# Layer 1 of a cross-interaction network: products of four selected lists in place of products with one base list

## The edit

The base list and six partner lists are replaced by four lists A, B, C, D of 128 fields each; the six chunks are the products AB, AC, AD, BC, BD, CD. ScalarE copies A, B and C from PSUM to SBUF, and D is read from PSUM. A fixed table says which field each row has in each list, so that every pair of two different fields occurs in a chunk (a pair's weight is set at its first occurrence, the others are zero). The 39 squares are made from rows 0 to 116 of list A in a seventh, fp32r pass with three terms (`sq`, `zsq`), which is now the last of a block; for block 0 it is issued after the third chunk of block 1. List D of block 0 is selected after the first chunk. GpSimd casts the matrix of D and symmetrises the weights in six parts in place of four. ScalarE's order of copies, of `w1h` parts and of `x1h` changes; the second `x1h` goes behind step (0, 6) of layer 2. The load of `xcol` goes ahead of the last four parts of w1. The first column sum is one step later.

The diff, cut to its core:

```diff
-FULL = 6
+LISTS = 4
+A, B_, C, D_ = range(LISTS)
+FACTORS = [(A, B_), (A, C), (A, D_), (B_, C), (B_, D_), (C, D_)]
+FULL = len(FACTORS)
 PT = FULL + 1
-RES = FULL
-RES_ROW = 32
-RES_TERMS = 3
-RES_PAIRS = F * (F + 1) // 2 - FULL * P
-RES_ROWS = (RES_TERMS - 1) * RES_ROW + RES_PAIRS
+SQ = FULL
+SQ_LOW_AT = 64
+SQ_ROWS = 117
 BW = N // 2
 NB = N // BW
 HEADS = 4
 HW = N // HEADS
 REST_ROW = 64
 ROWS_HL = REST_ROW + F
-SEL = (PT + 1) * P // 4
+SEL = LISTS * P // 4
 SEL_FIRST = 2
 AT_FIRST = SEL_FIRST * P // 4
-W0_PARTS = [(0, 1), (1, 2), (2, 4), (4, 7)]
+W0_PARTS = [(0, 1), (1, 2), (2, 3), (3, 4), (4, 5), (5, 7)]
...
-SHIFT_ORDER = [-1, 0, 1, 2, RES, 3, 4, 5]
-L1_ORDER = [0, 1, 2, 3, 4, RES, 5]
-SHIFTED = [(k, t) for k in range(NB) for t in SHIFT_ORDER]
-SHIFT_AT = {item: u for u, item in enumerate(SHIFTED)}
-AHEAD = 3
-TWO_SHIFTS = [(0, 0), (0, 5)]
-SEL_PARTS = [(-1, 0), (0, 1), (2, 4)]
-SEL_BY_DVE = (1, 2)
-SEL_BY_ACT = (4, PT)
-SYM_AFTER = [[], [0], [1, 2]]
-SPLIT = [(0, -1), (0, 0)]
+SELECTED = [(k, l) for k in range(NB) for l in range(LISTS)]
+SELECT_AT = {item: u for u, item in enumerate(SELECTED)}
+COPIED = {(0, A): 2, (0, C): 3, (0, B_): 5, (1, A): 6, (1, B_): 7, (1, C): 8}
+SEL_PARTS = [A, B_, D_]
 X_PARTS = [(0, AT_FIRST + BW), (AT_FIRST + BW, SEL + N)]
+X1H_AT = {(0, 6): 1}
 X1L_AT = {(1, 1): 1}
 Y1_AT = {(2, 1): 1}
-SUM_AT = {(j + 1, 6): j for j in range(TILES - 2)}
+SUM_AT = {(j + 1, 7 if j == 0 else 6): j for j in range(TILES - 2)}
...
+def rows_and_pairs():
+    rows = [[FIELD_NAMES.index(name) for name in row] for row in ROW_FIELDS.split()]
+    seen = set()
+    pairs = [[] for _ in range(PT)]
+    for r, fields in enumerate(rows):
+        for t, (a, b) in enumerate(FACTORS):
+            pair = frozenset((fields[a], fields[b]))
+            if pair not in seen:
+                seen.add(pair)
+                pairs[t].append((r, fields[a], fields[b]))
+        if r < SQ_ROWS:
+            pairs[SQ].append((r, fields[A], fields[A]))
+    return rows, pairs
...
+            def select_halves(l):
+                pe.wait_ge(sel_ready, 2 * (SEL_PARTS.index(l) + 1))
+                for half in range(2):
+                    at = slice(half * HW, (half + 1) * HW)
+                    if l == A:
+                        pe.wait_ge(rest_ready, half + 1)
+                    pe.matmul(half_bank(l, half)[:, at], sel[:, l, :], xhl[:, at],
+                              start=True, stop=True).then_inc(list_full if half else half_full, 1)
+            def select(k, l):
+                if (k, l) == (0, C):
                     pe.wait_ge(sel_dve_ready, 2)
-                if (k, t) == (0, RES):
-                    pe.wait_ge(sel_act_ready, 2)
-                if u >= len(shift_banks):
-                    was = SHIFTED[u - len(shift_banks)]
-                    if was[1] < 0:
-                        pe.wait_ge(base_ready, was[0] + 2)
-                    elif was[1] == RES:
-                        pe.wait_ge(res_ready, was[0] + 1)
-                    else:
-                        pe.wait_ge(z_ready, was[0] * FULL + was[1] + 1)
-                r = rows_of(max(t, 0))
-                pe.matmul(shift_bank(k, t)[0:r, :], sel[:, t + 1, 0:r], xhl[:, cols_of(k)],
-                          start=True, stop=True).then_inc(shift_full, 1)
+                if (k, l) == (0, D_):
+                    pe.wait_ge(sel_ready, 2 * len(SEL_PARTS))
+                if (k, l) == (1, A):
+                    pe.wait_ge(late_rest_ready, 1)
+                if (k, l) == (1, C):
+                    pe.wait_ge(copied, COPIED[0, A])
+                if (k, l) == (1, D_):
+                    pe.wait_ge(copied, COPIED[0, B_])
+                pe.matmul(list_bank(k, l)[:, :], sel[:, l, :], xhl[:, cols_of(k)],
+                          start=True, stop=True).then_inc(list_full, 1)
...
+            def squares(k):
+                if k == 0:
+                    pe.wait_ge(w0sq_ready, 2)
+                pe.wait_ge(sq_rest_ready, k + 1)
+                pe.matmul(l1out[k], w0sq[:, :], zsq[:, cols_of(k)], start=False, stop=True).then_inc(l1_done, 1)
...
-            for item in SHIFTED[:AHEAD]:
-                shift(*item)
+            select_halves(A)
+            select_halves(B_)
+            select(0, C)
             keep_warm(vbank[2], WARM_GAP)
-            todo = SHIFTED[AHEAD:]
-            for k in range(NB):
-                for t in L1_ORDER:
-                    layer1(k, t)
-                    for _ in range(2 if (k, t) in TWO_SHIFTS else 1):
-                        if todo:
-                            shift(*todo.pop(0))
+            layer1(0, 0)
+            select(0, D_)
+            layer1(0, 1)
+            layer1(0, 2)
+            select(1, A)
+            layer1(0, 3)
+            select(1, B_)
+            layer1(0, 4)
+            select(1, C)
+            layer1(0, 5)
+            select(1, D_)
+            layer1(1, 0)
+            layer1(1, 1)
+            layer1(1, 2)
+            squares(0)
+            layer1(1, 3)
+            layer1(1, 4)
+            layer1(1, 5)
+            squares(1)
...
+            def copy_half(l, half):
                 at = slice(half * HW, (half + 1) * HW)
-                act.wait_ge(shift_full if half else half_full, 1)
-                act.activation(base[:, at], split_bank(-1, half)[:, at], ACT.Copy).then_inc(base_ready, 1)
-            def copy_base(k):
-                act.wait_ge(shift_full, SHIFT_AT[k, -1] + 1)
-                act.activation(base[:, cols_of(k)], shift_bank(k, -1)[:, :], ACT.Copy).then_inc(base_ready, 1)
-            def head_res(k):
-                act.wait_ge(res_full, k + 1)
-                act.activation(zres[:, cols_of(k)], shift_bank(k, RES)[0:RES_ROWS, :], ACT.Copy).then_inc(res_head_ready, 1)
+                if l == B_:
+                    act.wait_ge(z_ready, 1)
+                elif half:
+                    act.wait_ge(list_full, 1)
+                else:
+                    act.wait_ge(half_full, 1)
+                act.activation(lists[:, l, at], half_bank(l, half)[:, at], ACT.Copy).then_inc(copied, 1)
+            def copy_list(k, l):
+                act.wait_ge(list_full, SELECT_AT[k, l] + 1)
+                act.activation(lists[:, l, cols_of(k)], list_bank(k, l)[:, :], ACT.Copy).then_inc(copied, 1)
+            def head_sq(k):
+                act.wait_ge(sq_ready, k + 1)
+                act.activation(zsq[:, cols_of(k)], sq[:, cols_of(k)], ACT.Copy).then_inc(sq_head_ready, 1)
...
-            act.activation(sel_out(0, *SEL_BY_ACT), sel_in(*SEL_BY_ACT), ACT.Copy).then_inc(sel_act_ready, 1)
-            copy_half_base(0)
-            copy_half_base(1)
-            act.activation(sel_out(REST_ROW, *SEL_BY_ACT), sel_in(*SEL_BY_ACT), ACT.Copy).then_inc(sel_act_ready, 1)
-            act.wait_ge(x_loaded[1], 16)
             head_x(2)
+            copy_half(A, 0)
+            copy_half(A, 1)
+            copy_list(0, C)
             head_x(3)
-            head_res(0)
+            copy_half(B_, 0)
+            copy_half(B_, 1)
+            copy_list(1, A)
+            copy_list(1, B_)
             head_w1(0)
+            copy_list(1, C)
             head_w1(1)
+            head_sq(0)
             head_w1(2)
-            copy_base(1)
-            for i in range(3, 6):
+            head_sq(1)
+            head_w1(3)
+            head_x1(0)
+            for i in range(4, NG):
                 head_w1(i)
-            head_x1(0)
-            head_res(1)
-            for i in range(6, NG):
-                head_w1(i)
-            head_x1(1)
             act.wait_ge(xcol_loaded, 16)
             for j, i in STEPS:
                 if KINDS[j][i] != "v":
                     scale(j, i)
+                if (j, i) in X1H_AT:
+                    head_x1(X1H_AT[j, i])
...
+            def product(k, t):
+                a, b = FACTORS[t]
+                if b == D_:
+                    dve.wait_ge(list_full, SELECT_AT[k, D_] + 1)
+                    other = list_bank(k, D_)[:, :]
+                else:
+                    dve.wait_ge(copied, max(COPIED[k, a], COPIED[k, b]))
+                    other = lists[:, b, cols_of(k)]
+                if (k, t) == (0, 4):
+                    dve.wait_ge(copied, COPIED[0, B_])
+                dve.tensor_tensor(z[:, t, cols_of(k)], other, lists[:, a, cols_of(k)], ALU.mult).then_inc(z_ready, 1)
+            def square(k):
+                a = lists[0:SQ_ROWS, A, cols_of(k)]
+                dve.tensor_tensor(sq[:, cols_of(k)], a, a, ALU.mult).then_inc(sq_ready, 1)
+            def rest_sq(k):
+                dve.wait_ge(sq_head_ready, k + 1)
+                out = zsq[0:F, cols_of(k)]
+                dve.tensor_tensor(out, sq[0:F, cols_of(k)], out.bitcast(F32), ALU.subtract).then_inc(sq_rest_ready, 1)
...
-            products(0, 1)
-            products(0, 2)
-            res_product(0)
-            products(0, 3)
-            products(0, 4)
-            res_rest(0)
-            products(0, 5)
```

(209 more changed lines are left out.)

## The program it belongs to

```python
# inputs (512, 39, 16); f0 (39*39, 128), f1 and f2 (128*39, 128)
x0 = inputs; xk = inputs; outs = []
for W in (f0, f1, f2):
    b, f, d = x0.shape
    g = xk.shape[1]
    z = jnp.einsum('bfd,bgd->bfgd', x0, xk).reshape(b, f * g, d)
    cur = jnp.einsum('bpd,pm->bmd', z, W)
    outs.append(cur)
    xk = cur
return jnp.sum(jnp.concatenate(outs, axis=1), axis=-1)
```

## Baseline

| what | value |
|---|---|
| times of three runs | 89.43, 89.47, 91.05 us; median 89.47 us |
| span of the profiled execution, slowest core (the page has no further time for it) | 88.1 us (87.4 to 88.1 us over the cores) |
| granted TensorE clock, medians of the two dies | 0.999 and 1.000 of full speed |
| busy: TensorE matmul, VectorE, ScalarE, GpSimd | 83.9, 68.4, 52.9, 65.0 us |
| first pass of layer 1 starts | 6.98 us |
| first pass of layer 2 starts | 21.55 us |
| stretch 7.0 to 14.0 us: TensorE, VectorE, ScalarE, GpSimd busy | 7.00, 4.48, 3.08, 5.68 us |
| stretch 14.0 to 21.5 us: the same | 7.13, 6.03, 5.15, 7.50 us |
| share of TensorE in the chain of work that ended last | 79% |

### Profiler output for the unedited kernel

The page is one execution under the profiler, slowest core; times in us unless marked ns, Lnnn a source line. Parts: engine busy times, 40 slices in busy tenths (PEclk is TensorE's granted clock), DMA queues, the critical chain, the costliest instruction groups (busy, mean ns, idle before and its releaser), DMA issues.

```text
span 88.1 us, 1663 instructions; the slowest of 8 cores (87.4 to 88.1 us)
## 1 busy us (share of the span) xinstructions
PE 83.9 (95%) x501; PEld 64.1 (73%) x501; DVE 68.4 (78%) x219; ACT 52.9 (60%) x164; POOL 65.0 (74%) x75
## 2 busy tenths in 40 slices
PE   5999998999999999999999999999999999999980
PEld 5965454443888887887887888788788788878660
DVE  4395784789388997998998698699599878899521
ACT  3583259790886597378287569747828748921310
POOL 1187789999978798769778968867985886897000
DMA  1898999999996100000000000000000000000010
GB/s 24 189 198 239 275 312 305 323 354 317 338 333 264 42 0 0 0 0 15 4 0 0 7 0 0 0 0 4 0 0 0 0 0 0 0 4 7 0 30 7
DMA packets 3521, 7.91 MB, mean 90 GB/s; under 512 B 682, under 2 KB 1258, under 8 KB 3384
## 3 DMA queue, kind: packets, MB, share of 16 engines
q1 hardware_dynamic: 3460, 7.69, 29.0%
q10 hardware_dynamic: 52, 0.11, 0.4%
HBM read 7.70 MB, written 0.10 MB: 89 GB/s over the span
## 4 chain that ended last, share of the span: by engine, by line
PE 79%; DMA 10%; SPq 4%; DVE 2%; ACT 2%; issue 1%; DVEq 0%
DMA w1raw<-w 10%; PE vbank L363 9%; PE vbank L364 9%; PE vbank L365 9%; PE sbank L361 8%; PE sbank L360 8%; PE sbank L359 8%; PE Sbank L333 6%; PE Sbank L381 3%; PE vbank L361 3%; PE vbank L360 3%; PE vbank L359 3%; PE l1bank L400 3%; PE vbank L400 2%; SPq L269 2%; PE l1bank L381 1%
## 5 line engine op out<-in xcount | busy, mean ns | idle before, releaser
L618 DVE SCALAR_TENSOR_TENSOR acc<-vbank,xcol,acc 128x128 f32<-128x128 f32 x168 | 46.1, 342 | 6.4 <-PE vbank L365 5.9
L487 ACT ACTIVATE prod<-sbank,xcol 128x128 f32<-128x128 f32 x128 | 36.3, 370 | 16.7 <-PE sbank L361 16.5
L691 POOL TENSOR_TENSOR prod<-prod,prod 128x512 f32<-128x512 f32 x24 | 31.0, 1291 | 4.2 <-ACT prod L487 1.5
L363 PE MATMUL vbank<-w1h,x1l 128*128 128x512 f32 (+1 forms) x37 | 15.6, 421 | 0.0
L364 PE MATMUL vbank<-w1h,x1h 128*128 128x512 f32 (+1 forms) x37 | 14.1, 380 | 0.0
L365 PE MATMUL vbank<-w1l,x1h 128*128 128x512 f32 (+1 forms) x37 | 14.1, 380 | 0.0
L681 POOL TENSOR_TENSOR w1l<-w1raw,w1h 128x512 fp32r<-128x512 f32 (+1 forms) x10 | 12.2, 1258 | 0.1
L359 PE MATMUL sbank<-w1h,x1h 128*128 128x512 f32 x29 | 11.6, 400 | 0.0
L361 PE MATMUL sbank<-w1h,x1l 128*128 128x512 f32 x29 | 11.4, 393 | 0.0
L360 PE MATMUL sbank<-w1l,x1h 128*128 128x512 f32 x29 | 11.4, 392 | 0.0
L704 POOL TENSOR_TENSOR prod<-prod,acc 128x256 f32<-128x256 f32 x7 | 5.1, 735 | 4.9 <-DVE acc L618 4.9
(11 more groups left out here) (90 smaller groups left out, 114.9 us busy)
## 6 DMA issues: line engine op xcount, KB each, us to landing
w1raw<-w SPq DMA_DIRECT2D x9, 256.0 KB, 8.4
w2raw<-w SPq DMA_DIRECT2D x4, 512.0 KB, 14.1
xd<-xdiag SPq DMA_DIRECT2D x1, 1280.0 KB, 11.7
w2raw<-w SPq DMA_DIRECT2D x1, 448.0 KB, 16.0
w0pair<-w SPq DMA_DIRECT2D x1, 384.0 KB, 7.8
w0pair<-w SPq DMA_DIRECT2D x2, 128.0 KB, 3.7
w0pair<-w SPq DMA_DIRECT2D x1, 256.0 KB, 5.6
w1raw<-w SPq DMA_DIRECT2D x1, 192.0 KB, 8.7
```

The source lines that it names most:

```text
L363: pe.matmul(out, l, wh, start=True, stop=False)
L487: op = act.activation(out[:, e * M:(e + 1) * M], sbank[k % RING][:, e * M:(e + 1) * M], ACT.Copy, scale=xcol[:, j * F + f + e:j * F + f + ...
L618: op = dve.scalar_tensor_tensor(a, src, x, a, ALU.mult, ALU.add)
L691: pool.tensor_tensor(p[:, :], o[:, :], p[:, :], ALU.add).then_inc(adds_done[j], 1)
```

## On the chip

Run time went up by 0.54%.

The changed kernel takes 90.05 us (median; the fastest run 89.95 us) against 89.53 us before. The ratio is 1.0054, 95% interval 1.0040 to 1.0068: slower, by half a per cent, and not the 2.2 us faster that was forecast.

What follows compares the result with a forecast made beforehand. The prediction took TensorE to bound the kernel where the change acts: 1.84 us from fewer selections plus 0.4 us of waiting, 2.2 us off 89.47 us, gave 87.3 us, with 8 chances in 10 between 86.7 and 88.5 us.

Steps and rivals of the forecast that it cites:

- VectorE was to keep 16 operations of 0.69 us: VectorE in layer 1: the change would leave it 16 operations, each still taking 0.69 us.
- GpSimd's ten `w1l` operations were to have room: GpSimd, ten parts in 12.16 us: begun near 12.7 us, ending at 24.9 us, before layer 2 wants the last at 25.5 us.
- Five selections in place of 13: TensorE in layer 1: eight selections fewer at 0.23 us each, 1.84 us less.
- Of 0.8 us of waiting in layer 1, 0.4 us was to go: TensorE in layer 1, mostly block 1 awaiting its base list copy: earlier ScalarE copies would save 0.4 of about 0.8 us.
- The first pass was to start where it did: Start of layer 1: unmoved, since the matrix of D costs GpSimd no more than the cast it replaces.
- An earlier start of layer 2 was to move the end by as much: Layer 2: TensorE busy 20.50 of 20.50 us against VectorE's 17.24 us, so an earlier start would carry through fully.
- The way to the other side: ScalarE's queue holds a copy behind a late w1 load; VectorE's products slip some 2.5 us, GpSimd's w1l too: 89.8 us.

## Afterwards

### Why the prediction was wrong

The kernel took 90.05 us where 87.3 us were forecast, slower by 0.5% where 2.4% faster was.

The main cause: the change turned VectorE operations that read one operand from PSUM into operations that read both from SBUF, and these and GpSimd's `w1l` operations, which run at the same time, hold each other up. Two VectorE operations of block 1 took 1.77 and 1.79 us and a third 1.15 us instead of 0.68 us, and GpSimd's ten `w1l` 14.7 us instead of 12.2 us (core 6). With nothing changed but the place of the operands (the second list read from PSUM, and the squares kept there, with one wait more ahead of each) the kernel took 87.55 us, 2.5 us less (2.7 us by the ratios to the kernel before, 1.0054 and 0.9755). With GpSimd's ten operations left out and the operands left in SBUF it took 87.41 us, while the same omission in the kernel before gave 0.2 us.

The Trainium skill, in SBUF — State Buffer, section "Who interferes with whom", says that a VectorE instruction with two SBUF inputs contends with a GpSimd instruction that reads SBUF, because its second input comes through a read interface that the two engines share; the same page's section "Summary: rules for kernel authors" adds that the second one to issue is blocked until the first finishes. The traces agree in the main: a product begun at 13.64 us ended at 15.41 us, 0.6 us after the GpSimd operation it met (13.05 us, 1.80 us long), and the same product with one operand in PSUM took 0.68 us. In one place they differ: the GpSimd operation recorded from 16.50 us was still not done when a product of 17.01 us went through in 0.67 us, and it ended 1.14 us after that product, so here the order of the recorded starts did not decide. The first of the two sections says too that an instruction with at most one SBUF input, outside the 2-port performance modes, does not contend with GpSimd; products of that form took 0.67 to 0.69 us beside GpSimd's `w1l` in the kernel before, in the changed one and with the operands moved.

Point by point:

- VectorE was to keep 16 operations of 0.69 us. This is the step that failed. The count was right, the duration was taken from operations that read one operand from PSUM. Nine of them had lost their PSUM operand: five products (two of block 0, three of block 1), both squares and both rests of squares. On core 6 three of the nine together were 2.7 us too long (1.09 + 0.47 + 1.11 us over 0.68 us each), on what had become the chain of waits.
- GpSimd's ten `w1l` operations were to have room, with 12.16 us for all and an end at 24.9 us. This failed for the same reason from the other side: they started at 13.05 us and ended at 27.74 us, later than the 25.5 us at which an early layer 2 would have wanted the last part. With only the products reading their second list from PSUM, layer 2 began at 19.48 us on the slowest core and still waited for `w1l`, and the kernel took 89.08 us. With the squares in PSUM as well, the ten took 12.2 us and nothing waited for them.
- Five selections in place of 13 were to take 1.84 us off TensorE. This was about right. With the operands in PSUM layer 1 took 12.26 us from its first pass to that of layer 2 (7.03 to 19.29 us, core 6) against 13.94 us before on the same core, 1.68 us less.
- Of 0.8 us of waiting in layer 1, 0.4 us was to go. The 0.8 us came from core 3, the slowest of that execution, where block 1 stood for its base list. On the other seven cores the same stretch was 13.93 to 13.95 us in place of 14.57 us, and twelve passes of 0.86 us, 13 selections and two short passes of 0.23 us make 13.8 us: there was next to nothing to win. That the version with the operands in PSUM gained 2.2 us by its ratio (0.9755 of 89.73 us), just the sum of the forecast, is in part luck. On core 6 the gain up to the last set of matmuls was 1.95 us: 1.68 us in layer 1, 0.15 us of an earlier first pass and 0.12 us in layer 2. How often a core of the kernel before stands as core 3 did was not measured.
- The first pass was to start where it did. Right: 7.13 us after, 7.18 us before on core 6.
- An earlier start of layer 2 was to move the end by as much. Right where GpSimd keeps up: with the operands in PSUM the last set of matmuls started 57.93 us behind the first pass of layer 2 (19.29 to 77.22 us, core 6), before 58.05 us. In the changed kernel it was 58.45 us on this core, where tile 0 waited for `w1l` and GpSimd's additions came late.
- The way to the other side was named as ScalarE's queue holding VectorE and `w1l` back by 2.5 us, with a time of 89.8 us. VectorE and `w1l` did slip by about that much, but not because of ScalarE: its copies and their order were the same in the version that took 87.55 us. That 89.8 us lies near the 90.05 us measured is chance.

That the kernel was only 0.5% slower is the sum of both: 2.2 us that the change saves when nothing is held up, less 2.7 us that the two engines lose in each other's way (both by the ratios).

### What to carry to other kernels

A VectorE duration may be carried over to a changed operation only if its operands stay in the same memories; where a copy lets an operation read SBUF twice, look at what GpSimd does at that time and price both engines, each with up to the other's full operation. Data that is copied out of PSUM may still be read from PSUM by VectorE as long as its bank lives, and here that, with the squares kept in PSUM too, was worth 2.5 us of 90 us. When one wait is taken off the critical path, check the next chain too: with only the products reading PSUM the kernel gained 1 us (90.05 to 89.08 us), because GpSimd's ten `w1l` stood right behind.

### What the runs showed of the hardware that was not expected

The hold-up works in both directions and no engine always loses: VectorE's 0.68 us became up to 1.79 us and GpSimd's 1.28 us up to 2.32 us (core 6), mostly in turns. A VectorE operation on only 39 partitions, the rest of a square, was held as long (1.79 us) as a product on 128 (1.77 us), and held GpSimd up too. Which operations are hit differs from core to core. On core 6 the square of block 1 took 0.69 us and the product behind it 1.77 us; on core 0 of the same execution the square was held too (group of VectorE, busy us, mean ns), and the product behind it took 1.75 us:

```profile
L575 DVE TENSOR_TENSOR sq<-lists 117x512 f32<-117x512 f32 x1 | 1.8, 1769 | 0.0
```

Layer 1 took 14.22 or 14.23 us on cores 2, 3, 6 and 7 and 14.87 to 14.92 us on cores 0, 1, 4 and 5 from its first pass to that of layer 2 (6.81 to 21.72 us on core 0). Yet core 0's last set of matmuls began at 79.75 us and core 6's at 79.80 us: on core 6, where layer 2 began earlier, it waited for GpSimd's `w1l` in tile 0, and from its first pass to the last set of matmuls it took 58.45 us against 58.03 us on core 0. The spans of all cores lie between 87.9 and 88.2 us.
